# A graph network on one core: stored masks, negated scores, per-step register loads, and two pieces moved beside other work

## The edit

It does the following. (1) The masks of all steps are made once, in the sort stage, in groups of four, and stored in HBM (`mask_rows`, 264 masks of 128 KB); an edge step loads its mask. (2) Scores are kept negated, so that maxima become minima and the exponential takes its bias straight from the tile; ACT's small negation goes. (3) Registers are loaded in aligned groups during the steps: DVE four values every step, PE one value a step every four steps, ACT two values a step every two steps; the sums by source use turns of 16 steps. (4) Layer 0's projection runs beside the index preparation, on PE and ACT, and the preparation waits for its own loads only. (5) The turn of the sums into rows is done at the start of the adjacency stage, and the state is set near its end.

```diff
-MASKED = -1.0e30
-EMPTY = -5.0e29
+MASKED = 1.0e30
+EMPTY = 5.0e29
...
-SU = 8
+SU = 16
...
+        mask_rows = dram("mask_rows", (KP + NG, P, TE), BF16)
...
+            for l in range(4):
+                act.dma_start(Wext[:, l * W2:l * W2 + D], gat_w[l]).then_inc(q["ld3"], 16)
+            for to, v in zip(score_cols, score_vecs):
+                act.wait_ge(q["memset"], 1)
+                act.dma_start(to, col(v)).then_inc(q["ld3"], 16)
+            for g in range(NB // XC):
+                act.dma_start(Xb[:, g * XC:(g + 1) * XC, :],
+                              a["x"][g * XC * P:(g + 1) * XC * P, :].rearrange("(b p) f -> p b f", p=P)
+                              ).then_inc(q[f"got{g}"], 16)
+            act.dma_start(Xb[:, NB // XC * XC:full, :],
+                          a["x"][NB // XC * XC * P:full * P, :].rearrange("(b p) f -> p b f", p=P)
+                          ).then_inc(q[f"got{NB // XC}"], 16)
...
-        for eng in (pe, dve, act, pool, sp):
-            eng.wait_ge(q["load"], 16 * (len(loads) + 2))
-        end_phase()
...
+        def project_first(s):
+            turned = [ring[:, h * GB * P:(h + 1) * GB * P] for h in range(2)]
+            n = NBP // GB
+            s.wait(pe)
+            s.wait(act)
+            def turn_group(g):
+                pe.wait_ge(q[f"got{min(g * GB // XC, NB // XC)}"], 32 if g * GB // XC == NB // XC else 16)
+                if g >= 1:
+                    pe.wait_ge(q["stage"], 2 * g)
+                for u in range(GB):
+                    m = pe.transpose(PS[:, 6 * 512 + u * P:6 * 512 + (u + 1) * P], Xb[:, g * GB + u, :], ident[:, :])
+                m.then_inc(q["transposed"], 1)
+            def multiply(g):
+                pe.wait_ge(q["stage"], 2 * g + 2)
+                if g >= 1:
+                    pe.wait_ge(q["out"], 4 * g)
+                for u in range(GB):
+                    o = 512 + u // 3 * 512 + u % 3 * W2
+                    m = pe.matmul(PS[:, o:o + W2], turned[g % 2][:, u * P:(u + 1) * P], Wext[:, 0:W2], start=True,
+                                  stop=True)
+                m.then_inc(q["product"], 1)
+            def stage(g):
+                act.wait_ge(q["transposed"], g + 1)
+                if g >= 2:
+                    act.wait_ge(q["product"], g - 1)
+                for c0, c1 in ((0, 512), (512, GB * P)):
+                    act.activation(turned[g % 2][:, c0:c1], PS[:, 6 * 512 + c0:6 * 512 + c1], ACT.Copy
+                                   ).then_inc(q["stage"], 1)
+            def rows_out(g):
+                act.wait_ge(q["product"], g + 1)
+                if g >= 2:
+                    act.wait_ge(q[f"st{g % 2}"], 16 * (g // 2))
+                for b0, m in ((0, 3), (3, GB - 3)):
+                    v = PS[:, 512 + b0 // 3 * 512:512 + b0 // 3 * 512 + m * W2].rearrange("p (b c) -> p b c", c=W2)
+                    act.activation(gst[g % 2][:, b0 * RC:(b0 + m) * RC].rearrange("p (b c) -> p b c", c=RC)[:, :, 1:RC],
+                                   v[:, :, 0:R], ACT.Copy).then_inc(q["out"], 1)
+                    act.activation(er0[:, g * GB + b0:g * GB + b0 + m].rearrange("p (b a) -> p b a", a=1),
+                                   v[:, :, D + 1:W2], ACT.Copy).then_inc(q["out"], 1)
+            def store(g):
+                act.wait_ge(q["out"], 4 * g + 4)
+                act.dma_start(gat_rows[g * GB * P:(g + 1) * GB * P, :].rearrange("(b p) f -> p b f", p=P),
+                              gst[g % 2].rearrange("p (b c) -> p b c", c=RC)).then_inc(q[f"st{g % 2}"], 16)
+            def groups(first, last):
+                for g in range(first, last):
+                    multiply(g)
+                    if g + 1 < n:
+                        turn_group(g + 1)
+            turn_group(0)
+            for g in range(n):
+                stage(g)
+                if g:
+                    rows_out(g - 1)
+                    store(g - 1)
+            rows_out(n - 1)
+            store(n - 1)
+            return groups
...
+        project_groups = project_first(s)
+        dve.wait_ge(q["ld2"], 96)
+        s(dve, lambda: dve.tensor_copy(srcF, srcR))
+        to_cols(srcF, alR)
+        project_groups(0, 1)
+        s.together((dve, lambda: dve.tensor_copy(src_cols[:, :], alR[:, 0:ET])),
+                   (dve, lambda: dve.tensor_copy(src_idx[:, :], alR[:, 0:ET])),
+                   (dve, lambda: dve.tensor_copy(dlocR, dstT)))
+        to_cols(dlocR, alR)
+        project_groups(1, 2)
+        s(dve, lambda: dve.tensor_copy(dst_cols[:, :], alR[:, 0:ET]))
...
+        project_groups(2, 8)
...
+        project_groups(8, NBP // GB)
...
+                for i in range(masks_before(r), masks_before(r + 1)):
+                    make_masks(i)
...
+        def masks_before(r):
+            groups = ET // L1U
+            return 0 if r == 0 else min(NMADE, LATE - BEGIN + (r - 1) * RUN * (groups - LATE) // ET)
+        def load_numbers(i):
+            b = i % MADE
+            if i >= MADE:
+                sp.wait_ge(q[f"st{b}"], 16 * (i // MADE))
+            sp.dma_start(made[b].rearrange("p (s e) -> p s e", e=TE),
+                         dloc_rows[i * MS:(i + 1) * MS, :].rearrange("(a s) e -> a s e", a=1)
+                         .to_broadcast([P, MS, TE])).then_inc(q[f"dl{b}"], 16)
+        def make_masks(i):
+            b = i % MADE
+            dve.wait_ge(q[f"dl{b}"], 16 * (i // MADE + 1))
+            dve.tensor_scalar(made[b], made[b], iota_p[:, :], MASKED, ALU.not_equal, ALU.mult).then_inc(q["m_ready"], 1)
+        def store_masks(i):
+            b = i % MADE
+            sp.wait_ge(q["m_ready"], i + 1)
+            sp.dma_start(mask_rows[i * MS:(i + 1) * MS, :, :].rearrange("s p e -> p s e"),
+                         made[b].rearrange("p (s e) -> p s e", e=TE)).then_inc(q[f"st{b}"], 16)
...
+                if 0 <= g - BEGIN < NMADE:
+                    load_numbers(g - BEGIN)
+                if 0 <= g - BEGIN - 2 < NMADE:
+                    store_masks(g - BEGIN - 2)
...
+        def turn_sums():
+            per = 4
+            groups = [range(b, min(b + per, NBP)) for b in range(0, NBP, per)]
+            space = lambda g: PS[:, (4 + g % 4) * 512:(4 + g % 4) * 512 + len(groups[g]) * P]
+            for g, blocks in enumerate(groups):
+                if g >= 4:
+                    pe.wait_ge(q["evac"], g - 3)
+                for j, b in enumerate(blocks):
+                    m = pe.transpose(space(g)[:, j * P:(j + 1) * P], Sf[:, b, :], ident[:, :])
+                m.then_inc(q["mm"], 1)
+            for g, blocks in enumerate(groups):
+                act.wait_ge(q["mm"], g + 1)
+                act.activation(Sf[:, blocks[0]:blocks[-1] + 1, :], space(g).rearrange("p (b c) -> p b c", c=D), ACT.Copy
+                               ).then_inc(q["evac"], 1)
+            sp.wait_ge(q["evac"], len(groups))
+            sp.dma_start(sums_t.rearrange("p (b c) -> p b c", c=P), Sf).then_inc(q["store"], 16)
+        def empty_state(s):
+            dve.wait_ge(q["store"], 16)
+            s(dve, lambda: dve.memset(S[:, :], 0.0))
+            s.together((dve, lambda: dve.memset(Sb[:, :, MAX], EMPTY)),
+                       (dve, lambda: dve.tensor_copy(Sb[:, :, ER], er0[:, :])))
...
+            turn_sums()
...
+            empty_state(s)
...
+        count_regs = {e.engine: [e.alloc_register(f"count{i}") for i in range(n)]
+                      for e, n in ((pe, 1), (dve, 2), (act, 2), (sp, U))}
+        def counts_of(eng, regs):
+            to = count_regs[eng.engine][0:len(regs)]
+            for x, y in zip(to, regs):
+                eng.reg_alu(x, y, 1, ALU.max)
+            return to
...
-        def step_row(r, before, behind=0):
-            return steptab, r * KS + U - before, before + U + behind, [(r, before)]
-        def pipeline(eng, body, lag, tables, U=U, K=K, side_by_side=()):
-            def registers(used, tab, first, count):
-                regs = step_regs[eng.engine][used:used + count]
-                for o in range(0, count, 32):
-                    m = min(32, count - o)
-                    eng.load(regs[o:o + m], tab[0:1, bass.ds(first + o, m)])
-                return regs
+        def pipeline(eng, body, lag, table, rows, every, first=None, U=U, K=K):
+            regs = step_regs[eng.engine]
+            def values(at, rows):
+                n = -(-len(rows) // width) * width
+                raw = regs[0:n]
+                eng.load(raw, table[0:1, bass.ds(at * width, n)])
+                waited = iter(counts_of(eng, [x for x, (r, _) in zip(raw, rows) if r == NEED]))
+                return [next(waited) if r == NEED else eng.snap(x, min_val=LIMIT[r][0], max_val=LIMIT[r][1])
+                        for x, (r, _) in zip(raw, rows)]
             def part(base, us, begin, end):
-                found, used = {}, 0
-                for tab, first, count, rows in tables:
-                    regs = registers(used, tab, base * len(rows) + first, count)
```

(123 more changed lines are left out.)

219 lines of the change are left out of this document (121 added, 98 removed).

## The computation

```python
def _L0_gnn_ref(h, src, dst, W, attn_l, attn_r):          # one attention layer
    feat = h @ W
    el, er = feat @ attn_l, feat @ attn_r
    e = leaky_relu(el[src] + er[dst], 0.2)
    m = segment_max(e, dst)
    ex = exp(e - m[dst])
    denom = segment_sum(ex, dst)
    return segment_sum((ex / denom[dst])[:, None] * feat[src], dst)

x = layernorm(x + _L0_gnn_ref(x, src, dst, ...))
x = layernorm(x + _L1_gnn_ref(...))   # edge_attr_128 summed by source, then dense layers
x = layernorm(x + _L2_gnn_ref(...))   # three attention layers like L0, with edge scores and batch norm
x = layernorm(x + _L3_gnn_ref(...))   # five layers of h + segment_sum(h[src], dst), dense, batch norm
```

## The kernel as it stood

| what | us |
|---|---|
| median of three runs (lowest, highest) | 8277.64 (8272.74, 8280.19) |
| span of the profiled execution | 8265.9 |
| PE busy, weight loads busy | 5352.1 (65%), 4178.9 (51%) |
| ACT busy | 4612.0 (56%) |
| DVE busy | 4566.5 (55%) |
| POOL busy | 4195.4 (51%) |
| moved by DMA | 1219.30 MB, 148 GB/s on average |

### Profiler output for the unedited kernel

One profiled execution on the slowest core, in us unless ns is written; L12 is line 12 of the kernel. 1 busy time (PEld: TensorE's weight loads), 2 busy tenths in 40 slices (PEclk: granted clock), 3 DMA queues, 4 the chain that ended last, 5 costly groups with the idle time before them and its releaser, 6 DMA issues. The chain is left out here.

```text
span 8265.9 us, 141750 instructions
## 1 busy us (share of the span) xinstructions
PE 5352.1 (65%) x31293; PEld 4178.9 (51%) x31294; DVE 4566.5 (55%) x12677; ACT 4612.0 (56%) x9736; POOL 4195.4 (51%) x4209
## 2 busy tenths in 40 slices
PE   3211214735886477777567777577776789898996
PEld 2100004735775255555455555455554668686775
DVE  3400003546887677777577777677777454545445
ACT  1188882005775377777567776577765344434444
POOL 1777776775663277777377775577774000000000
PEclk9655556867998799999799999799998899999998
DMA  3333335854552166666366665466663567585674
GB/s 83 101 104 106 104 105 163 225 149 137 134 135 80 44 143 144 143 145 144 97 143 144 143 145 126 116 144 144 144 144 88 187 220 262 193 272 186 213 254 144
DMA packets 867526, 1219.30 MB, mean 148 GB/s; under 512 B 132976, under 2 KB 713386, under 8 KB 866388
## 3 DMA queue, kind: packets, MB, share of 16 engines
q1 hardware_dynamic: 350948, 583.84, 22.7%
q0 software_dynamic: 134144, 280.83, 16.5%
q10 hardware_dynamic: 381744, 348.10, 14.8%
HBM read 908.23 MB, written 306.54 MB: 147 GB/s over the span
## 5 line engine op out<-in xcount | busy, mean ns | idle before, releaser
L1233 POOL DMA_INDIRECT ring<-gat_rows,src_idx x2496 | 2473.3, 991 | 1044.3 <-issue 1043.1
L1889 PE MATMUL ps<-wide,features 128*128 128x504 f32 (+1 forms) x6370 | 1435.2, 384 | 15.1 <-DVE features L1789 15.1
L1453 PE MATMUL ps<-ring,xT_b 128*128 x8192 | 1202.7, 293 | 260.1 <-ACT xT_b L1545 247.4
L1505 DVE CUSTOM_DVE_ANT_0 xT_a<-ps,rows_mask,xT_a 128x512 f32<-128x512 f32 x1024 | 768.4, 750 | 1014.4 <-issue 760.0
L1889 PEld LDWEIGHTS ps<-wide,features 128*128 128x128 f32 x6370 | 1155.7, 189 | 246.5 <-DVE wide L1757 16.1
L1453 PEld LDWEIGHTS ps<-ring,xT_b 128*128 128x128 f32 x8192 | 1081.2, 205 | 328.7 <-issue 327.1
L1429 ACT ACTIVATE al_cols<-ps 128x504 f16<-128x504 f32 x1536 | 823.2, 588 | 590.2 <-issue 517.3
L1418 PE MATMUL ps<-al_cols,w_static 128*128 128x504 f16 x1536 | 622.4, 405 | 697.4 <-ACT al_cols L1429 561.9
L1537 ACT ACTIVATE xT_a<-xT_a,state 128x514 f32<-128x514 f32 x1024 | 742.6, 725 | 587.5 <-DVE xT_a L1505 409.3
L711 POOL DMA_INDIRECT by_src<-ring,state x832 | 803.5, 966 | 255.9 <-issue 253.0
L1083 POOL TENSOR_TENSOR x_nodes<-x_nodes,last_state 128x1280 f32<-128x1280 f32 x3 | 9.9, 3312 | 1786.4 <-SPq L242 1786.4
(11 more groups left out here) (401 smaller groups left out, 8417.4 us busy)
## 6 DMA issues: line engine op xcount, KB each, us to landing
counts<-al_cols ACTq DMA_DIRECT2D x1536, 126.0 KB
xT_a<-counts SPq DMA_DIRECT2D x245, 756.0 KB, 4.3
rows_mask<-dloc_rows ACTq DMA_DIRECT2D x1052, 128.0 KB
xT_b<-counts SPq DMA_DIRECT2D x150, 812.0 KB
xT_a<-counts SPq DMA_DIRECT2D x95, 812.0 KB
ring<-by_src SPq DMA_DIRECT2D x52, 1040.0 KB, 6.7
ring<-in_edge_attr SPq DMA_DIRECT2D x103, 512.0 KB, 4.5
ring<-gat_rows,src_idx POOLq DMA_INDIRECT x2912
```

Of the source, the lines that this page charges most:

```text
L1233: pool.indirect_dma_start(ring[:, o:o + RC], None, table[:, :], bass.IndirectOffsetOnAxis(src_idx[:, t * W + u:t * W + u + 1], 0)).then_in ...
L1453: m = pe.matmul(bank(BO + v % 2, R), pw[v % 4][:, w * P:(w + 1) * P], ring[:, w * RC:][:, bass.ds(look(SLOT, u - 7), R)], start=w == 0, st ...
L1505: dve.tensor_tensor_reduce(out=m[:, 0:TE], in0=spread(u)[:, 0:TE], in1=mask[u % 4], scale=1.0, scalar=m[:, TE + 1:TE + 2], op0=ALU.add, op ...
L1889: m = pe.matmul(bank_of(w), H2[:, (i * 2 + x) * D:(i * 2 + x + 1) * D], wide[n % 2][:, o:o + width_of(w)], start=i == 0 and x == 0, stop=F ...
```

## Measured

Change in run time: -3.0%.

The changed kernel takes 8032.51 us (median of four runs, 8024.43 to 8043.81); the kernel before took 8278.92 (8272.74 to 8283.68) beside it. The ratio is 0.9703, 95% interval 0.9689 to 0.9717. The profiled execution is the slowest of the four: its own time is 8043.81 us, its span 8042.5, against a span of 8265.9 before.

The account below looks back on a forecast made before the run. The prediction took the kernel as a chain of stages, each with its own limit, about half touched by the change. Terms of -60, +20, -15, -22, -85 and -25 us sum to -187, so 8090 us, range 8000 to 8190.

Parts of the forecast that it names:

- Layer 0's edges: Layer 0's edge stage, 672 us: steps at about 2.0 us instead of 2.24 and fewer turn stalls give about 590 us, -85 us.
- floor of 541 us: Layer 0's edges: POOL's 416 gathers at 1.0 plus 0.3 us each can't take less than 541 us.
- The rival: All edge stages: a register load costs about 2 us whatever its size, paid by DVE every step; about 9200 us, slower 0.03.
- Opening: Kernel start: projection runs beside index preparation, earlier loads add some 15 us, interleaved groups hold it up a little; -60 us.
- Sort: Queue of 832 POOL scatters, 1069 us: making, storing and loading masks fits beside it but adds DMA traffic; +20 us.
- Sums by source: Stage summing by source: gaps at loop edges go until POOL binds it; -15 us.
- The turn of the sums: Between adjacency and layer 0's edges: this piece goes, apart from the memset; -22 us.
- Layers 1 to 3: Later layers' edges, bound by POOL's gathers: only shorter tails and gathers perhaps 1% shorter; -25 us.
- The tails: Ends of layers 1 to 3: lighter DVE and ACT shorten them by 5 us each.

## Afterwards

### Why the forecast was right in its number and wrong in its largest reason

The change made the kernel 3% faster: 8032.5 us against 8278.9. The forecast was 8090 us, with a range from 8000 to 8190. The main cause is that registers are no longer loaded for a whole loop turn at once. A register load took about 60 to 65 ns a value, 1.3 to 2.0 us for 20 to 32 values, and PE, DVE and ACT each made such loads at the edge of every loop turn. The ring of dependences between these engines ran dry at each of the 15 edges in layer 0's edges, which cost 5.4 us each. Layer 0's edges went from 680.0 to 598.6 us. With the masks made in the step and ACT's small copy back, so that only the spread loads were left there, they took 597.9. With the masks and negated scores kept but registers loaded for eight steps at a time they took 655.6. By the same means the sums by source gained 22 of their 24 us: with eight steps' values loaded together there, that stage took 428.5 us instead of 406.7. The shorter tails of layers 1 to 3, 47 us, are put down to it by elimination (below). The other large gains, 52 us in the opening and 24 at the turn of the sums, come with moving these pieces beside other work; the traces show the stretches gone, and no run put them back.

Point by point:

- **Layer 0's edges, forecast -85, measured -81.** The size was right by luck and the reason was not. The forecast said that DVE was full, and that without the mask's 0.35 us and ACT's negation a step would fall from 2.24 to about 2.0 us. It counted the stalls at the turns too, up to 5 us each. Its two terms, 0.24 us in each of 256 steps (some 60 us) and up to 5 us in each of 15 stalls (some 75), add up to far more than the 85 that it settled on. The first gave nothing and the second all. The step stayed at 2.26 us, whether DVE was busy 324 us of 400 or 372, and ACT 324 or 361. What failed is the inference from a high busy sum to a limit. In the trace before, DVE's maximum waited for PE in 96 of 224 steps, inside a turn 0.30 us, and an engine that waits for another isn't the limit. The step is set by a ring over the queues of PE, DVE and ACT, 4.45 us for two steps, in which ACT's evacuation stands behind a score that it doesn't need. With the evacuation put first the stage took 583.4 us, and POOL's gathers, now back to back at 1.06 us each, were its limit. The forecast's floor of 541 us was low, since it took 1.0 us for a gather.
- **The rival, a register load of 2 us however few values it fetches, and so 9200 us: refuted.** Four values took 0.33 us, eight 0.59, twenty-four 1.60. The Trainium skill ("DMA: Bandwidth & Descriptors", section "Latency and other measured facts") gives a floor of about 600 ns for `tensor_load`. These rows show medians of 316 to 343 ns, so the floor doesn't hold here; the measurement decides.
- **Opening, forecast -60, measured -52.** The projection did move beside the preparation. Of the 8 us missing the interleaving is about 3: with the projection's first groups taken out of the preparation's way an 18 us wait of DVE fell to 2, but 8 us of it came back as a wait for PE further on, and the positions began only 3 us earlier. Loading `x` by another queue gave 1 us more, within the scatter. The other 4 or so are not explained.
- **Sort, forecast +20, measured +9.** Mis-sized. The forecast took the longer gathers of later stages as its measure; the scatters of the sort grew only from 966 to 976 ns. Without mask making the sort took 1058.1 us, the time of before, so the masks are all of it.
- **Sums by source, forecast -15, measured -24;** the mechanism was right. The forecast had POOL bind the stage after 15 us; that it does so at all is not shown. **The turn of the sums, forecast -22, measured -24.**
- **Layers 1 to 3, forecast -25, measured -57.** The gathers gave the 10 us that the sum had for them, but that is luck: between versions with the same code in these layers their time moved by 22 us (3199 to 3221). The tails, forecast at 5 us each, gave 47.5 us: each layer ends 27 us after its last gather, not 43. Before, the maxima on both sides of the last turn's edge were 10.9 us apart, and when the last gather began, 7 or 8 maxima of the layer were still to come; after the change it is 3 or 4. The tails stayed at 26 to 30 us with the masks in the step, with ACT's copy back, with both, and with registers of eight steps at a time. What is left are the loads of 16 steps at once; that is by elimination and not shown, since no run put them back alone.
- **Dense layers, +4 us,** was not forecast. In the other runs of the changed kernel and its variants this stretch took 244.0 to 246.3 us, against 244.1 before, so most of it is scatter of the one execution.
- The terms gave -187 us where the traces show -223, and 32 of the 36 us missing are the tails of layers 1 to 3.

The stored masks and the negated scores, which are a good part of the change's text, are worth 34 us together (8060.3 us without either, 8026.1 with both), all of it in layers 1 to 3 and none in layer 0: 31 us by shorter gathers (986 ns each on average instead of 998) and 9 by shorter tails, less 8 in the sort. The forecast had the gathers of these layers shorter "perhaps by 1%", because DVE and ACT have less to do. The traces show the mechanism more closely: a gather takes 944 ns unless it begins while DVE runs one of its larger operations between SBUF tiles, and then it ends 0.81 to 0.85 us after that operation. 561 of 2496 gathers were long in this way with both parts in the kernel, and 729 without them. What moves the two queues against each other in this way is open; an added DVE operation of the mask's kind held 30 gathers itself, while others held fewer.

### What to carry to other kernels

Before calling an engine full, look at what its longest operation waits for: if it waits again and again for another engine, look for a ring over the queues. What shortened it here was the order in one queue (an operation stood behind one that it doesn't need), and not less work. Count the gap at each loop edge apart from the step: divide the stage by its steps, subtract the step inside a turn, and what is left is what spreading the register loads can give. And don't take an operation's mean duration as its floor: look whether it is of two kinds, and what runs on the other engine when the long ones begin. Put first in ACT's queue, the evacuation sped the stage up, but more gathers then began during DVE's slope operation, and their mean rose from 1.00 to 1.06 us.

### What the runs showed of the hardware

- A register load from SBUF takes 59 ns a value on ACT and 63 to 65 on DVE and PE, and 70 to 90 ns besides: 4 values 0.32 to 0.34 us, 8 values 0.59, 16 values 1.03, 24 values 1.60, 32 values 2.0 (ACT) to 2.1 (DVE).
- A gather issued by POOL takes 944 ns, or, if it begins during one of DVE's larger operations between SBUF tiles, it ends 0.81 to 0.85 us after that operation: so 561 of 2496 in layers 1 to 3 of the changed kernel, 74 to 76 of 416 in layer 0, and none of those that began with DVE idle or on PSUM.
- By this the mean duration of a gather in layers 1 to 3 lay between 978 and 1008 ns from version to version, without a wait of POOL, and the gathers of the three layers took between 3199 and 3273 us. Differences under 20 us between two versions can't be read from the total alone; they have to be read stage by stage.
- The Trainium skill ("SBUF — State Buffer", section "SBUF: two separate sides") says that a DVE operation in a two-port mode locks GpSimd out of the port that both share, and so delays descriptors. The gathers agree with it as far as they go: 214 of 248 that began during the slope operation alone, from SBUF to SBUF, were held, and none of 591 that began while DVE ran only operations on PSUM. In which mode DVE ran these operations the traces don't show.
